# Weights scaled in place and transposed, and a 3x3 tile's chain in three pieces, in a two-layer convolution and attention kernel

### What does this kernel compute?

```python
# x: (8, 512, 32, 32), weights as given; C = 256, N = 2 bottlenecks, HEADS = 4, HD = 64
def cbs(x, w, p, pad):
    return silu(bn_eval(conv2d(x, w, pad), p))

def _L0_conv_ref(x, ...):
    t = cbs(x, cv1_w, cv1_bn, 0)                       # 1x1
    ys = [t[:, :C], t[:, C:]]
    for i in range(N):
        yi = ys[-1]
        z = cbs(yi, m_cv1_w[i], m_cv1_bn[i], 1)        # 3x3
        z = bot_attention(z, m_qkv_w[i], m_rw[i], m_rh[i])   # softmax(q (k + r)) v over 1024 positions
        z = silu(bn_eval(conv2d(z, m_cv2_w[i], 0), m_cv2_bn[i]))
        ys.append(yi + z)
    return cbs(concatenate(ys, axis=1), cv2_w, cv2_bn, 0)

def _L1_conv_ref(x, conv, S, T):
    # group of each channel by argmax of S and T; 1x1 convolution masked to equal groups,
    # scaled by the softmax gains, output channels permuted by p[p], p = argsort(t)
    ...

x = x + _L0_conv_ref(group_norm(x), ...)
x = x + _L1_conv_ref(group_norm(x), ...)
```

### What was edited?

In the setup GpSimd multiplies a staged weight tile in place by its row factors, and TensorE transposes it by the identity; the tap sums are made from scaled weights. The first weight loads are issued first and the small tables later; a group's scale is planned two groups ahead instead of one. Layer 1's preparation becomes seven kinds of steps spread among the weight groups, its masks partly on GpSimd; the batch norms' tables are gathered into one wide table; the position operands are made in one batch; the end of setup is divided between GpSimd and VectorE and TensorE no longer waits for it except ahead of a 3x3 convolution. In the images the end of a 3x3 tile becomes three steps (conv_end, m1_silu, m1_split), with convolution rows, projections, maxima and steps of the next normalisation between them in the first bottleneck; v's first two tiles and q's second-half projection move, and the closing convolution's output step comes one turn later.

```diff
 def setup_plan():
+    plan("w_load", 0)
+    plan("table_load")
+    plan("w_load", 1)
+    plan("w_load", 2)
+    plan("x_load", 0)
+    plan("other_load")
     plan("constants")
-    plan("x_load", 0)
-    for g in range(3):
-        plan("w_load", g)
     plan_group_scale(0)
-    plan("layer1_rows")
+    plan("l1_keys")
+    plan_group_scale(1)
+    plan("l1_row", 0)
     for g in range(len(GROUPS)):
-        if g + 1 < len(GROUPS):
-            plan_group_scale(g + 1)
         plan_group_banks(g)
+        if g + 2 < len(GROUPS):
+            plan_group_scale(g + 2)
         if g + 3 < len(GROUPS):
             plan("w_load", g + 3)
+        if g < 2:
+            plan("l1_row", g + 1)
         if g == 1:
+            plan("l1_ranks")
             plan("gn_stats", 0, 0)
...
+            plan("l1_masks")
+        if 3 <= g < 3 + CT:
+            plan("l1_rows", g - 3)
+        if g == 4:
+            plan("bn_tables")
+        if g == 7:
+            plan("l1_weights")
+        if g == 8:
+            plan("r_operands")
-    plan("layer1_product")
     plan("bn_factors")
-    plan("r_operands")
     plan("setup_end")
...
 # TensorE, w_bank
-ins = e.matmul(setup_bank(use.slot)[:, n * P:(n + 1) * P], w,
-               diag[:, g % 3, m + (by_plane and unit_at == 0), :], start=True, stop=True)
+ins = e.transpose(setup_bank(use.slot)[:, n * P:(n + 1) * P], w, ident[:, :])
...
 # GpSimd, w_scale
-for m in range(GROUPS[g][2]):
-    ins = e.tensor_scalar(diag[:, g % 3, m, :], ident[:, :], row[:, g % 3, 3, m:m + 1], 0.0, ALU.mult, ALU.add)
+for m in range(rows):
+    ins = e.tensor_scalar(src[:, m, :], src[:, m, :], row[:, g % 3, 3, m:m + 1], 0.0, ALU.mult, ALU.add)
...
 # images, first bottleneck (b == 0)
-for row in range(3):
-    plan_conv(i, b, 0, 1, row, 0)
+    conv_end(m, 0)
 next(ahead, None)
-conv_end(0, 0)
-conv_end(1, 0)
-for row in range(2):
-    plan_conv(i, b, 0, 1, row, 1)
+for m in range(HT):
+    m1_silu(m, 0)
+for m in range(HT):
+    m1_split(m, 0)
+plan_conv(i, b, 0, 1, 0, 0)
+plan_conv(i, b, 0, 1, 0, 1)
+next(ahead, None)
+for row, k in ((1, 0), (1, 1), (2, 0)):
+    plan_conv(i, b, 0, 1, row, k)
 conv_end(0, 1)
-for row in range(3):
-    plan_conv(i, b, 1, 1, row, 0)
+piece("q", 0, 0)
+m1_silu(0, 1)
+piece("k", 0, 0)
+m1_split(0, 1)
 next(ahead, None)
-piece("q", 0, 0)
-piece("k", 0, 0)
...
 conv_end(1, 1)
+next(ahead, None)
+next(maxima)
+piece("v", 0)
+m1_silu(1, 1)
+next(maxima)
+piece("v", 1)
+m1_split(1, 1)
...
-AMONG = {0: ("q", 0, 1), 1: ("q", 1, 1)}
+AMONG = {0: ("q", 0, 1), 4: ("q", 1, 1)}
```

More of the change, by code:

```diff
@@ L439, in plan_cv2 @@
                 plan("cv2_half", i, m, n, use, half)
-                if half:
-                    plan("cv2", i, m, n, use, w, again_ring.take(("dve_x1", ("cv2", i, m, n))))
+                if not half:
+                    yield
+            if n == 0 and m == 0:
                 yield
+            plan("cv2", i, m, n, use, w, again_ring.take(("dve_x1", ("cv2", i, m, n))))
+            yield
         def cv2(i, m, n):
@@ L502, in piece, with m1_silu, m1_split @@
                 plan(*(() if kind == "v" else ("project",)), *key, banks.take(1.3 if kind == "v" else 2.6, 1.6, freed_by), w)
+            m1_use = {}
             def conv_end(m, n):
                 banks.ends(conv_use[b, m, n], 2.6 if b == 0 else 3.9, 2.2, b == 0)
-                plan("conv_end", i, b, m, n, conv_use.pop((b, m, n)), wide_ring.take(("dve_lo", ("m1", i, b, m, n))))
-                for _ in range(NORM_PARTS.get((b, n, m), 0)):
-                    next(ahead, None)
+                m1_use[m, n] = conv_use.pop((b, m, n)), wide_ring.take(("dve_lo", ("m1", i, b, m, n)))
+                plan("conv_end", i, b, m, n, *m1_use[m, n])
+            def m1_silu(m, n):
+                plan("m1_silu", i, b, m, n, *m1_use[m, n])
+            def m1_split(m, n):
+                plan("m1_split", i, b, m, n, *m1_use[m, n])
             if b == 0:
@@ L551, in plan_bottleneck @@
                 next(maxima)
+                piece("v", 0)
+                m1_silu(1, 1)
+                m1_split(1, 1)
+                next(maxima)
+                piece("v", 1)
             if (i, b) != (B - 1, NB - 1):
                 plan("c3_load", i, b)
-            for at, count in HALF_1[b]:
+            for at, count in HALF_1:
                 piece(*at)
@@ new lines, in tensor @@
+                elif kind == "l1_row":
+                    r, = a
+                    e.wait_ge(*dve_small.at("l1_diag", r))
+                    once(pool_small, "ones")
+                    for t in range(CT):
+                        ins = e.matmul(ps_o[:, 0, t * P:(t + 1) * P], ones, row_diag[:, t, :], start=True, stop=True)
+                    ins.then_inc(*o_full.up("l1_row", r))
+                elif kind == "l1_rows":
+                    m, = a
+                    once(pool_small, "l1_masked")
+                    once(dve_small, "gn_mean", 0, 0)
+                    if m:
+                        e.wait_ge(*dve_small.at("l1_wf", m - 1))
+                    for t in range(CT):
+                        ins = e.matmul(ps_o[:, 0, :], one_hot[:, t, m * P:(m + 1) * P], wl[:, t, :], start=t == 0, stop=t == CT - 1)
+                    ins.then_inc(*o_full.up("l1_rows", m))
+                elif kind == "l1_weights":
@@ L851, in tensor @@
                     e.wait_ge(*act_cast.at("w_l1", CT - 1, 1))
[L852 to L857, removed]
+                    e.wait_ge(*dve_small.at("r_parts"))
+                    once(dve_small, "ident16")
+                    for t in range(NB * HT):
+                        ins = e.transpose(ps_o[:, 1, :].bitcast(F16)[:, t * P:(t + 1) * P], r_parts[:, t, :, :].rearrange("p a b -> p (a b)"), ident16[:, :])
+                    ins.then_inc(*o_full.up("r"))
                 elif kind == "setup_end":
-                    e.wait_ge(*dve_small.at("setup"))
-                    e.wait_ge(*pool_small.at("setup"))
+                    for k in range(len(banks_of(GROUPS[-1]))):
+                        once(act_cast, "w", len(GROUPS) - 1, k)
+                        once(dve_lo, "w", len(GROUPS) - 1, k)
                 elif kind == "gn_mean":
@@ L880, in tensor @@
                     i, b, m, n, use, row, k = a
+                    once(pool_small, "setup")
                     if b == 1:
@@ L1041, in scalar @@
                         e.activation(one_hot16[:, t, :], one_hot[:, t, :], ACT.Copy).then_inc(*act_cast.up("one_hot", t))
[L1042 to L1048, removed]
+                elif kind == "l1_rows":
+                    m, = a
+                    f = row_l1[:, 3:4]
+                    e.wait_ge(*dve_small.at("l1_factor", m))
+                    e.activation(wf, wf, ACT.Copy, scale=f).then_inc(*act_cast.up("l1_scaled", m))
+                    e.wait_ge(*act_cast.now())
+                    e.activation(v_split[:, m, 0, :], wf, ACT.Copy).then_inc(*act_cast.up("l1_hi", m))
+                elif kind == "l1_weights":
                     for c in range(CT):
@@ L1160, in row_factors, with row_to_diag @@
                 small(e.reciprocal(r[:, 2, :], unit_out))
+            def row_to_diag(r):
+                col = (sm[:, 5, 1, :], sm[:, 4, 0, :], sm[:, 3, 0, :])[r]
+                for t in range(CT):
+                    ins = e.tensor_scalar(row_diag[:, t, :], ident[:, :], col[:, t:t + 1], None, ALU.mult)
+                ins.then_inc(*dve_small.up("l1_diag", r))
             def bc(ap, n):
@@ L1203, in vector @@
                     small(e.scalar_tensor_tensor(sm[:, 5, 1, :], sm[:, 4, 1, :], float(C), key_base, ALU.mult, ALU.add))
[L1204 to L1209 removed]
+                    row_to_diag(0)
+                elif kind == "l1_row":
+                    r, = a
+                    e.wait_ge(*o_full.at("l1_row", r))
+                    small(e.tensor_copy((k_row, s_row, g_row)[r], ps_o[:, 0, :]))
+                    if r < 2:
+                        row_to_diag(r + 1)
+                elif kind == "l1_ranks":
                     for t in range(CT):
@@ L1338, in vector @@
                     i, b, m, n, use, w = a
-                    tile = ("m1", i, b, m, n)
                     if b == 0:
@@ L1456, in gpsimd @@
                     small(e.iota(iota_k, pattern=[[1, C]], base=0, channel_multiplier=0, allow_small_or_imprecise_dtypes=True), "iota")
-                    small(e.memset(pick[:, :], 0.0), "pick_zero")
-                    for quarter in range(4):
-                        pat = [[0, H], [-1, W]] if quarter % 2 == 0 else [[-1, H], [0, W]]
-                        small(e.affine_select(out=img(pick[:, :]), in_=img(pick[:, :]), compare_op=ALU.not_equal, fill=R_UNIT,
-                                              base=-32 * quarter, pattern=pat, channel_multiplier=1), "pick", quarter)
                 elif kind == "w_scale":
@@ L1473, in gpsimd @@
-                    if by_plane:
-                        taps = stage[g % 3].rearrange("p (c d x) -> p c d x", d=3, x=3)
```

(46 more changed lines are left out.)

217 lines of the change are left out of this document (109 added, 108 removed).

### What does the profiler show before the change?

One profiled execution on the slowest core, in us unless ns is written; L12 is line 12 of the kernel. 1 busy time (PEld: TensorE's weight loads), 2 busy tenths in 40 slices (PEclk: granted clock), 3 DMA queues, 4 the chain that ended last, 5 costly groups with the idle time before them and its releaser, 6 DMA issues.

```text
span 3302.1 us, 62928 instructions
## 1 busy us (share of the span) xinstructions
PE 2951.3 (89%) x27780; PEld 1628.3 (49%) x27780; DVE 1950.7 (59%) x2679; ACT 1719.1 (52%) x2148; POOL 1126.3 (34%) x807
## 2 busy tenths in 40 slices
PE   3658999989998999989999899989999899999997
PEld 3525544544545545555445445455455454455453
DVE  5646565665657645665656656576565646566463
ACT  1224655374743737355553738337463656538372
POOL 1213541152511544135411525114431445015151
PEclk8879999999999999999999999999999999999998
DMA  4200010100002010100101000020001001010001
GB/s 140 90 26 30 2 39 27 52 30 25 16 26 80 2 39 11 67 30 2 39 27 52 30 39 2 26 80 2 39 14 64 30 1 40 27 55 2 1 8 45
DMA packets 35905, 112.01 MB, mean 34 GB/s; under 512 B 12976, under 2 KB 15024, under 8 KB 32944
## 3 DMA queue, kind: packets, MB, share of 16 engines
q1 hardware_dynamic: 35632, 107.98, 9.0%
HBM read 85.69 MB, written 22.28 MB: 33 GB/s over the span
## 4 chain that ended last, share of the span: by engine, by line
PE 67%; DVE 14%; ACT 10%; issue 4%; POOL 3%; DMA 1%; SPq 0%; POOLq 0%; DVEq 0%; ACTq 0%
PE ps_u L781 36%; PE ps_u L948 11%; PE ps_u L795 5%; DVE row_max L1375 4%; PE ps_o L969 4%; PE ps_u L922 3%; PE ps_o L970 3%; PE ps_o L971 3%; ACT ps_u L1131 2%; ACT wide L1131 2%; DVE wide L1152 1%; DVE probs L1385 1%; POOL y_rest L1495 1%; DVE o_nat L1395 1%; PE ps_u L817 1%
## 5 line engine op out<-in xcount | busy, mean ns | idle before, releaser
L1375 DVE TENSOR_REDUCE row_max<-ps_u 128x2 f32<-128x1024 f32 x512 | 616.6, 1221 | 228.6 <-PE ps_u L922 228.4
L1517 POOL TENSOR_TENSOR probs<-wide,probs 128x1024 f16<-128x1024 f32 x256 | 544.9, 2131 | 167.8 <-ACT probs L1135 157.2
L948 PE MATMUL ps_u<-qk 64*128 64x512 f16 x3072 | 422.5, 381 | 72.3 <-DVE probs L1385 35.2
L969 PEld LDWEIGHTS ps_o<-v_ext,probs 128*128 128x128 f16 x4096 | 374.9, 96 | 170.3 <-issue 139.3
L1152 DVE SCALAR_TENSOR_TENSOR wide<-wide 128x512 f32<-128x512 f32 x256 | 180.9, 709 | 433.7 <-ACT wide L1015 376.5
L969 PE MATMUL ps_o<-v_ext,probs 128*128 128x65 f16 x4096 | 431.7, 193 | 0.9
L970 PE MATMUL ps_o<-v_ext,probs 128*128 128x64 f16 x4096 | 429.1, 195 | 0.0
L971 PE MATMUL ps_o<-v_ext,probs 128*128 128x65 f16 x4096 | 426.4, 191 | 0.0
L781 PE MATMUL ps_u<-y_pad,w_c 128*128 128x512 f16 x1728 | 394.1, 383 | 0.0
L970 PEld LDWEIGHTS ps_o<-v_ext,probs 128*128 128x128 f16 x4096 | 380.5, 97 | 4.3
L971 PEld LDWEIGHTS ps_o<-v_ext,probs 128*128 128x128 f16 x4096 | 381.5, 99 | 0.0
(11 more groups left out here) (215 smaller groups left out, 4606.2 us busy)
## 6 DMA issues: line engine op xcount, KB each, us to landing
w_c<-w_c_dram SPq DMA_DIRECT2D x7, 3072.0 KB, 10.1
w_c<-w_c_dram SPq DMA_DIRECT2D x8, 2304.0 KB, 9.2
xn<-in_x_dram SPq DMA_DIRECT2D x32, 512.0 KB, 5.7
o_nat<-in_x_dram SPq DMA_DIRECT2D x64, 256.0 KB, 2.8
out_dram<-qk SPq DMA_DIRECT2D x32, 512.0 KB, 2.6
w_c_dram<-w_c SPq DMA_DIRECT2D x1, 3072.0 KB, 9.8
qk<-in_L_conv_m_cv_w_dram SPq DMA_DIRECT2D x2, 1152.0 KB, 7.1
probs<-in_L_conv_m_cv_w_dram SPq DMA_DIRECT2D x2, 1152.0 KB, 11.4
```

The costliest lines, as they stand in the source:

```text
L948: ins = e.matmul(ps_u[:, use.slot + q, :], lhsT, rhs, start=k == 0, stop=k == 3)
L969: e.matmul(o, p_part(s, 0)[:, cols], v_ext[:, jt, h, 0:HD + 1], start=first, stop=False)
L1375: e.reduce_max(row_max[:, g % 2, :, it, half], ps_u[:, use.slot:use.slot + 2, :], axis=AX.X).then_inc(*dve_max.up(i, b, g, half, it))
L1517: e.tensor_tensor(p_part(s, 1), wide[:, w.slot, :], p_part(s, 0), ALU.subtract).then_inc(*pool_lo.up("p", i, b, s))
```

### How long did it take before?

| | before |
|---|---|
| time, median of 3 | 3306.73 us (3301.99 to 3308.95) |
| profiled execution, its own time | 3303.84 us |
| its span | 3302.1 us |
| TensorE busy | 2951.3 us (89%) |
| VectorE busy | 1950.7 us (59%) |
| ScalarE busy | 1719.1 us (52%) |
| GpSimd busy | 1126.3 us (34%) |
| chain that ended last, by engine | PE 67%, DVE 14%, ACT 10%, issue 4%, POOL 3% |

### What was expected?

The prediction took a chain of waits to bound the setup and TensorE the images. From 3306.7 us it took 53 for setup and 15 for the images: 3239 us, range 3205 to 3272 us.

### What happened to the run time?

Run time went down by 4.4%.

The kernel with the change takes 3157.86 us (3157.68 to 3158.14), beside 3304.36 us for the kernel before in the same comparison: a ratio of 0.9555, 95% interval 0.9539 to 0.9572.

A forecast was written before the change was run, and what follows sets the result against it.

The forecast's parts named there:

- The images' term: In the images: cutting the tile chain recovers some waits, the new order loses some; -15 us, under 1 us a bottleneck.
- three waits of TensorE: In the images, over sixteen bottlenecks: 52.8 us ahead of maxima, 23.8 ahead of projections, 19.4 on ACT's q and k casts.
- the way to the other side: Images lose 4 us a bottleneck, 64 in all, by longer-held banks and buffers; setup gains only 45: 3326 us; slower 0.05.
- The setup's term: In the setup: late load, keys chain, layer-1 products and tail removed, GpSimd's whole-tile scaling added; net -53 us.
- The early first load: In the setup: the first weight load goes out at once instead of landing 23.1 us in; about -11 us.
- The products among the weight groups: In the setup: layer-1 products, 147 to 181 us on the chain, done among the weight groups; about -25 us.
- The keys' wait: In the setup: TensorE's wait for layer-1 keys, cut into rows between weight groups; about -20 of 34.1 us.
- A transpose: In the setup: a transpose of a weight block costs the same as the matmul it replaces, 365 ns.
- The scale of a whole tile: In the setup: GpSimd scales a 2304-wide tile in about 3.8 us against 0.4 for a diagonal; ten groups 34 us.
- the 15 us of exposure: In the setup: of 34 us of GpSimd scaling, planned two groups ahead, 15 us let be exposed.
- The batched tail: At the setup's tail: tables and position operands are batched; about -12 us.

### Why was the prediction wrong?

The direction was right, the size was not: 67 us forecast, 146.5 us measured. The main cause is the images: TensorE waits 72.5 us less there for what stood behind a whole 3x3 tile, or behind the closing convolution's step, in VectorE's list, and its matmuls take 30 us less, since fewer of them run at the low clock behind such waits. With the setup of after and the images' order of before the kernel took 3262.6 us, so the new order inside the images gave 105 us, and the setup 42 us.

**The images' term, -15 us, is the step that failed.** The forecast named three waits of TensorE (52.8 us ahead of the maxima, 23.8 us ahead of the projections, 19.4 us for the casts of q and k) and took, without a working, that a chain cut in three recovers under 1 us a bottleneck of them. Those three alone fell by 26 us; 43 us more went in two waits that it put at nothing, 21.8 us ahead of v's projections and 21.2 us ahead of the bottlenecks' closing 1x1, both now zero. Four things were missed.

- *What the chain holds up.* In before, a 3x3 tile's end occupied VectorE 5.2 us, of which it stood 1.73 us and 0.70 us for ScalarE, with row maxima, q's and k's scaling and the next image's group means behind it in its list. With the pieces planned together again in the new order the kernel took 3265.7 us, 108 us more than after. Cutting only the first pair of tiles, in the old order, gave 27 us (3217.9 to 3190.9); putting only the first bottleneck's two later tiles back in one go cost 27 us, only the second bottleneck's last tile 21.5 us. In that last edit TensorE's order is the same with and without: the gain comes from what VectorE and ScalarE do first.
- *The new order alone would have lost.* With whole chains the new order is 48 us slower than the old one (3265.7 to 3217.9 us). So the way to the other side that the forecast named, in-order engines losing more in the images, is real without the cut, and the cut is what turns it round. But the forecast had the loss come from banks and buffers held longer, and the rows show another: TensorE's product for the next image's group variance waited 44.8 us behind two whole tiles on VectorE, and with the group means moved ahead of those tiles 27 us came back.
- *The closing convolution.* The forecast had no term for its output step moving one turn back. Planned as before it cost 26.7 us (3184.6 us): VectorE waited in it for ScalarE and for a reload while the split that TensorE needed stood behind it. The row that told it was in the trace, 21.2 us of waits ahead of the bottlenecks' closing 1x1, with the releaser named.
- *The clock behind a wait.* In before the 1x1 after its 2.65 us wait ran 4.35 us for 2.75, at a granted clock down to 0.50. Over the five groups whose waits fell (logits, maxima, two kinds of projections, the closing 1x1), 72.5 us of waiting and 30 us of busy time went, together the images' 105 us within 3 us. With the closing convolution's step planned as before and matmuls of no use in that wait, the 1x1 ran at full speed in every image (91.0 us for 97.1 without them), though the kernel's time stayed the same (3183.6 and 3184.6 us). The Trainium skill, "TensorE: Matmul & The Clock Gate", section "What's actually happening", says that the clock is set by how busy the engine has been recently; the trace agrees, with 0.50 behind the wait and 1.00 where there was none, though not every such wait was followed by the low clock.

The two moves inside attention gave nothing: undone, 3161.1 us with runs from 3155.8 to 3162.2 us.

**The setup's term, -53 us, was near its 42 us, but by errors that cancelled.** The early first load was put at 11 us and is worth 18 (18.4 us lost with the small loads first). The products among the weight groups were put at 25 us and are worth 8.5. The keys' wait of 34.1 us was to shrink by 20 and is still 22.2 us. A transpose was taken at the price of the product it replaces; that product has two matmul records of 365 ns a block, the transpose one, and going back to products cost 10.7 us. The scale of a whole tile was put at 3.8 us and took 2.2, and the ten groups 24 us instead of 34; a second pass over all groups, 21 us of GpSimd, cost 8.2 us, so the 15 us of exposure were too many if the first pass shows as much as the second. The batched tail was not tried alone; the 14.9 us that TensorE stood ahead of its product, of which the forecast took 12 away, are 2.35.

The parts add up when each is put on top of the one before: the new setup 42 us (3304.4 to 3262.6), the closing convolution's step and an earlier last shift row another 45 (to 3217.9), the new order with the cut 60 (to 3157.9). Taken out of the finished kernel the closing step is worth only 27 of those 45, so the same edit has two prices. Two rows tell where most of the 18 us lie: in the old order the closing 1x1's matmuls were also 13.5 us shorter with these two edits (104.5 to 91.0), in the new one 6.1 (97.1 to 91.0), and the logits waited 9.8 us less (72.3 to 62.5), in the new one no less (62.4 both). Whether these 9.8 us come from the step or from the shift row, no run tells.

### What carries over to other kernels?

When an engine works through its list in order, a step that waits twice for another engine costs its waits to everything behind it; cut it where it waits and put the other tile's pieces in between, and move a step that nobody needs yet behind the one that the bottleneck engine waits for. To price such a change, sum all waits of the bottleneck engine by releaser, not only those beside the edit, and add the slow matmuls that follow a wait. The sum is not the gain but what there is to gain from: of 191.9 us of waits in the five groups 72.5 went. A reorder and a cut can have opposite signs alone, and an edit's price depends on what else is in, so test each without the other.

### What did the runs show of the hardware?

Some of VectorE's operations on SBUF stretch while GpSimd works. From the setup of after, VectorE first, then GpSimd:

```profile
84.64 0.54 DVE L1286 TENSOR_SCALAR y_plain<-wino 128x512 f32<-128x512 f32 x1
...
88.19 1.59 DVE L1286 TENSOR_SCALAR y_plain<-wino 128x512 f32<-128x512 f32 x1
```

```profile
88.23 1.26 POOL L1550 TENSOR_TENSOR wino<-wino,y_pad 128x512 f32<-128x512 f32 x1 [0.63 <-DVE y_pad L1287]
```

The same operation takes 0.54 us alone and 1.59 us beside GpSimd's product of 1.26 us, 1.05 us longer. A reduction does not stretch: the second of these, VectorE's, lies wholly inside the first, GpSimd's, and takes the 0.69 us that it takes elsewhere.

```profile
39.72 1.55 POOL L1535 TENSOR_TENSOR w_cv<-qk 128x768 f32<-128x768 f32 x1
39.95 0.69 DVE L1282 TENSOR_REDUCE wino<-y_plain 128x1 f32<-128x512 f32 x1
```

The Trainium skill, "SBUF — State Buffer", section "SBUF: two separate sides", says that the two engines share one pair of ports under an exclusive lock, which only some of VectorE's operations need; the stretched operation agrees. No run here takes GpSimd away from these stretches, so what it costs the setup is open.
